# Flamingo block: the fourth attention cut into two half-batches, its first half beside the transform FFN, and the dense units of two FFNs on three PSUM banks

## What was changed

Three things are edited together. The units of FFN 3 and 5 use PSUM banks 4 to 6 in place of 4 to 7, and their weights a ring of three buffers. The third attention puts queries, product with the values, transposed output and projection in bank 7, its scores stay in two other banks, the scores of the next tile are issued right behind the product with the values, and a tile takes three steps in FFN 5 in place of four, so that nothing of it is left behind the eighth unit. The fourth attention is made in two blocks of four tiles with 21 steps each: block 0 beside the second half of FFN 5 (three steps to a unit), block 1 behind it. Its scores use two banks and are made for half of the heads of a tile at a time, with one exponential of 1,024 columns for each half.

Engine by engine, the core of the diff. SyncE, the weights:

```diff
         Kp = kpair[:, 0:KC * B * 2 * S].rearrange("p (c b h s) -> p c b h s", c=KC, b=B, h=2)
 
 
-            for n in range(FF[3]):
-                if n >= 2:
-                    sp.wait_ge(f3["up_lo"], n - 1)
-                    sp.wait_ge(f3["down_lo"], n - 1)
-                sp.dma_start(wring[:, n % 2, 0:W1COLS], w1_in[n % C1]).then_inc(f3[f"land{n % 2}"], 16)
-            for n in range(FF[5]):
-                if n < 2:
-                    sp.wait_ge(f3["up_lo"], FF[3] - 1 + n)
-                    sp.wait_ge(f3["down_lo"], FF[3] - 1 + n)
-                else:
-                    sp.wait_ge(f5["up_lo"], n - 1)
-                sp.dma_start(wring[:, n % 2, 0:W2COLS], w2_in[n % C2]).then_inc(f5[f"land{n % 2}"], 16)
-                if n == 1:
-                    sp.dma_start(sel3, sel3_in).then_inc(s_sel3, 16)
+            for g in range(FF[3] + FF[5]):
+                if g >= 3:
+                    l, n = chunk_of(g - 3)
+                    sp.wait_ge(Fs[l]["up_lo"], n + 1)
+                    if l == 3:
+                        sp.wait_ge(f3["down_lo"], n + 1)
+                l, n = chunk_of(g)
+                src, cols = (w1_in[n % C1], W1COLS) if l == 3 else (w2_in[n % C2], W2COLS)
+                sp.dma_start(ring[g % 3][:, 0:cols], src).then_inc(f3[f"land{g % 3}"], 16)
             sp.wait_ge(f5["up_lo"], FF[5])
+            sp.wait_ge(A[6]["masked"], 16)
+            sp.dma_start(sel3, sel3_in).then_inc(s_sel3, 16)
             for c in range(2):
                 sp.dma_start(wring[:, c, 0:2 * W3COLS], w3_in[c]).then_inc(f7[f"land{c}"], 16)
```

TensorE, the dense units and the steps of the third attention:

```diff
@@ -814,47 +839,44 @@
 
             def up_3(n):
 
-                half, c, k = n // C1, n % 2, n % 4
+                half, c = n // C1, n % 2
                 pe.wait_ge(f3["up_lo"], n + 1)
-                if n >= 2:
-                    pe.wait_ge(f3["h"], n - 1)
-                gate_up(ps[:, 4 + (3 * k) % 4, :], c, 0, half)
                 if n >= 1:
                     pe.wait_ge(f3["act"], n)
-                gate_up(ps[:, 4 + (3 * k + 1) % 4, :], c, 1, half).then_inc(f3["up"], 1)
+                gate_up(ps[:, 4, :], c, 0, half)
                 if n >= 1:
                     pe.wait_ge(f3["mid"], n)
-                mm(ps[:, 4 + (3 * k + 2) % 4, :], sel1[:, (n % C1) * P:(n % C1 + 1) * P],
+                gate_up(ps[:, 5, :], c, 1, half).then_inc(f3["up"], 1)
+                if n >= 1:
+                    pe.wait_ge(f3["h"], n)
+                mm(ps[:, 6, :], sel1[:, (n % C1) * P:(n % C1 + 1) * P],
                    gT[0:3 * EP1, half * HALF:(half + 1) * HALF]).then_inc(f3["cw"], 1)
 
             def gate_5(n):
 
                 pe.wait_ge(f5["x_lo"], 2 * (n // C2) + 2)
                 pe.wait_ge(f5["up_lo"], n + 1)
-                if n == 0:
-                    pe.wait_ge(f3["h"], FF[3] - 1)
-                elif n == 1:
-                    pe.wait_ge(f3["mid"], FF[3])
-                else:
-                    pe.wait_ge(f5["act"], n - 1)
-                gate_up(ps[:, 4 + 2 * (n % 2), :], n % 2, 0, n // C2)
-
-            def linear_5(n):
                 if n == 0:
                     pe.wait_ge(f3["act"], FF[3])
                 elif n == 1:
                     pe.wait_ge(f3["h"], FF[3])
                 else:
                     pe.wait_ge(f5["h"], n - 1)
-                gate_up(ps[:, 5 + 2 * (n % 2), :], n % 2, 1, n // C2).then_inc(f5["up"], 1)
+                gate_up(ps[:, 4 + 2 * n % 3, :], n % 2, 0, n // C2)
+
+            def linear_5(n):
+                if n == 0:
+                    pe.wait_ge(f3["mid"], FF[3])
+                else:
+                    pe.wait_ge(f5["act"], n)
+                gate_up(ps[:, 4 + (2 * n + 1) % 3, :], n % 2, 1, n // C2).then_inc(f5["up"], 1)
...
+            def queries_4(k):
+
+                w = kc(L("wq2"))
+                xT_ready(4, 2 * k + 2)
+                if k == 2:
+                    pe.wait_ge(A[0]["o_read"], NT + 4)
+                elif k % 2:
+                    pe.wait_ge(a["kq_done"], 4 + 2 * k)
+                for c in range(KC):
+                    for i in range(KC):
+                        ins = mm(ps[:, 7, c * D:(c + 1) * D], w[:, i, c * P:(c + 1) * P], xT[:, i, k * D:(k + 1) * D],
+                                 i == 0, i == KC - 1)
+                    ins.then_inc(a["kq_full"], 1)
+
             def attention_4(h, s):
 
+                t0, k0 = 4 * h, 2 * h
                 if s == 0:
                     back_to_tokens(3, h)
-                elif s in (3, 4):
-                    layernorm_T_pair(4, 2 * h + s - 3)
-                elif s == 5:
-                    xT_ready(4, 4 * h + 4)
-                    projection_T(kc(L("wq2")), xT, h, 2 * h)
-                elif 7 <= s < 23:
-                    t, part = 4 * h + (s - 7) // 4, (s - 7) % 4
-                    if part == 0:
-                        scores_4(t)
-                    elif part == 1:
+                if s in (2, 4):
+                    layernorm_T_pair(4, k0 + s // 2 - 1)
+                if s in (3, 5):
+                    queries_4(k0 + (s - 3) // 2)
+                if s == 5:
+                    scores_4(t0)
+                for i in range(4):
+                    t = t0 + i
+                    if s == turn(h, i):
                         pe.wait_ge(a["p_ready"], t + 1)
-                        if t == 0:
+                        if i == 0:
+                            pe.wait_ge(a["kq_done"], 8 + 4 * h)
                             pe.wait_ge(s_piece, PIECES * CLEAN)
+                        else:
+                            pe.wait_ge(A[0]["o_read"], NT + t)
                         PT = P4[:, t % 2, :].rearrange("p (j c n) -> p j c n", j=4, c=KC)
-                        pv(a, t, 2 * h, lambda n, b: PT[:, n % 4, n // 4, b * S:(b + 1) * S], Vp, 8, 34)
-                    elif part == 2:
-                        out_T(a, t, 2 * h + 1, oN4)
-                    else:
-                        out_projection(a, t, 2 * h + 1, L("wo2"), oT4)
-                elif s in (24, 25):
-                    if s == 25:
-                        pe.wait_ge(A[0]["o_read"], NT + 4 * h + 4)
-                    layernorm_T_pair(5, 2 * h + s - 24)
+                        pv(a, t, 7, lambda n, b: PT[:, n % 4, n // 4, b * S:(b + 1) * S], Vp, 8, 34)
+                        if i < 3:
+                            scores_4(t + 1)
+                    if s == turn(h, i) + 1:
+                        out_T(a, t, 7, oN4)
+                    if s == turn(h, i) + 2:
+                        out_projection(a, t, 7, L("wo2"), oT4)
+                if s == turn(h, 3) + 1:
+                    layernorm_T_pair(5, k0)
+                if s == turn(h, 3) + 5:
+                    layernorm_T_pair(5, k0 + 1)
+
```

TensorE, the fourth attention, the calls, and the serial part that goes:

```diff
+            a6 = A[6]
+
+            def project_6(h, kind, k):
+
+                src, w = (ctxT, kc(L("wk3"))) if kind == 0 else (xT, kc(L("wq3")))
+                i = pair6(h, kind, k)
+                if i % 4:
+                    pe.wait_ge(a6["raw"], i)
+                elif h:
+                    pe.wait_ge(a6["o_norm"], 4)
+                else:
+                    pe.wait_ge(A[0]["o_read"], NT + NT)
+                for u in range(2):
+                    for c in range(KC):
+                        ins = mm(ps[:, 7, u * D:(u + 1) * D], src[:, c, tok(4 * h + 2 * k + u)], w[:, c, :], c == 0, c == KC - 1)
+                ins.then_inc(a6["pr_full"], 1)
+
+            def transpose_6(h, kind, k):
+                pe.wait_ge(a6["normed"], pair6(h, kind, k) + 1)
+                if kind:
+                    pe.wait_ge(a6["T_done"], pair6(h, 0, k) + 1)
+                for u in range(2):
+                    src = k6[:, 2 * k + u, :] if kind == 0 else xn[:, 4 * h + 2 * k + u, :]
+                    for c in range(KC):
+                        ins = pe.transpose(ps[:, 2 * h + k, (2 * u + c) * P:(2 * u + c + 1) * P], src[:, c * P:(c + 1) * P], ident)
+                ins.then_inc(a6["T_full"], 1)
+
+            def values_6(h, q):
+
+                w = kc(L("wv3"))
+                if q:
+                    pe.wait_ge(a6["v_done"], 4 * h + 2)
+                else:
+                    pe.wait_ge(a6["raw"], pair6(h, 1, 1) + 1)
+                for i in range(4):
+                    b = 8 * h + 4 * q + i
+                    for r in range(2):
+                        for k in range(KC):
+                            ins = mm(ps[r * S:(r + 1) * S, 7, i * P:(i + 1) * P], ctxT[:, k, b * S:(b + 1) * S],
+                                     w[:, k, r * P:(r + 1) * P], k == 0, k == KC - 1)
+                ins.then_inc(a6["v_full"], 1)
+
+            def scores_6(t, c):
+
+                h = t // 4
+                if t % 4 or c:
+                    pe.wait_ge(a6["p_ready"], 2 * t + c)
+                else:
+                    pe.wait_ge(a6["T_done"], pair6(h, 1, 1) + 1)
+                    pe.wait_ge(a6["masked"], 8 * h + 8)
+                for m, js in enumerate(((0, 2), (1, 3))):
```

(253 more changed lines are left out.)

356 lines of the change are left out of this document (161 added, 195 removed).

## What the kernel has to compute

```python
# x: 16 batches x 64 tokens x 256; context ctx: the same shape; xn = layernorm(x)
# layer 4 (third attention, 16 heads of 16):
q, k = clean(xn @ Wq.T + bq), clean(ctx @ Wk.T + bk)
p = softmax over keys of clamp(q . k) / 4
x += gate * (layernorm(clean(p @ v @ Wo.T + bo)) * residual_scale ...)
# layer 5 (transform FFN): h = silu(xn @ W1.T) * (xn @ W3.T); x += gate * fwht(h) @ W2.T
#   (the Hadamard transform is folded into W2 before)
# layer 6 (fourth attention, 32 heads of 8):
q, k, v = xn @ Wq.T, from ctx @ [Wk; Wv].T
q, k = rmsnorm(q), rmsnorm(k)        # per head
x += gate * softmax(q . k / sqrt(8)) @ v
```

## The kernel as it stood

| what | before |
|---|---|
| time, median of 3 (us) | 903.74 |
| profiled execution (us) | 903.2 |
| its span (us) | 901.3 |
| PE busy | 779.3 us (86%) |
| DVE busy | 586.5 us (65%) |
| ACT busy | 436.1 us (48%) |
| POOL busy | 326.3 us (36%) |

### One profiled run, no edit

The page is one execution under the profiler, slowest core; times in us unless marked ns, Lnnn a source line. Parts: engine busy times, 40 slices in busy tenths (PEclk is TensorE's granted clock), DMA queues, the critical chain, the costliest instruction groups (busy, mean ns, idle before and its releaser), DMA issues.

```text
span 901.3 us, 15183 instructions
## 1 busy us (share of the span) xinstructions
PE 779.3 (86%) x5472; PEld 585.8 (65%) x5472; DVE 586.5 (65%) x1204; ACT 436.1 (48%) x824; POOL 326.3 (36%) x431
## 2 busy tenths in 40 slices
PE   5887769488989999999999988759773999899996
PEld 3666636365667777767777757548663995566764
DVE  4869432763889964765777756645685436388886
ACT  2453111227445655554555434524337323499995
POOL 5101420243785554543444533345320130044430
PEclk9969669669999999989999989869985558999999
DMA  9600000000122222221222300002000000011111
GB/s 361 192 2 1 1 0 1 1 0 19 52 88 88 88 88 89 87 71 56 69 71 71 110 25 24 24 14 69 1 1 1 5 14 12 0 36 35 37 33 47
DMA packets 15958, 44.72 MB, mean 50 GB/s; under 512 B 2008, under 2 KB 3184, under 8 KB 15288
## 3 DMA queue, kind: packets, MB, share of 16 engines
q1 hardware_dynamic: 15752, 42.83, 15.1%
q0 software_dynamic: 144, 1.05, 0.4%
HBM read 42.82 MB, written 1.05 MB: 49 GB/s over the span
## 4 chain that ended last, share of the span: by engine, by line
PE 49%; DVE 23%; ACT 14%; issue 7%; POOL 6%; DMA 1%; ACTq 1%; DVEq 0%; POOLq 0%
PE ps L532 45%; ACT kpair_r L1052 3%; ACT act_s L1347 3%; DVE x L1453 2%; DVE xn L1375 2%; POOL vpair L416 2%; ACT probs_r L1052 2%; DVE st L1456 2%; DVE hid_h_r L1557 1%; DVE hid_h L1676 1%; POOL probs_r L393 1%; DVE mid_t L1669 1%; DVE early L1730 1%; PE ps L549 1%; ACT kpair L1303 1%
## 5 line engine op out<-in xcount | busy, mean ns | idle before, releaser
L532 PE MATMUL ps<-qT_r,probs_r 128*128 128x512 f32 x768 | 230.6, 403 | 10.1 <-POOL probs_r L393 4.3
L532 PEld LDWEIGHTS ps<-qT_r,probs_r 128*128 128x128 f32 x768 | 143.1, 191 | 45.3 <-POOL probs_r L393 8.3
L532 PE MATMUL ps<-probs_r 128*128 128x512 f32 x288 | 116.3, 444 | 8.4 <-DVE hid_h_r L1557 8.1
L393 POOL TENSOR_TENSOR probs_r<-wring,probs_r 128x512 fp32r<-128x512 f32 x72 | 98.7, 1372 | 51.7 <-ACT probs_r L1052 51.0
L1052 ACT ACTIVATE probs_r<-wring 128x512 fp32r<-128x512 f32 (+1 forms) x128 | 67.7, 530 | 56.3 <-PE ps L532 54.0
L532 PE MATMUL ps<-xn_r,probs_r 128*128 128x512 f32 x288 | 90.9, 397 | 0.0
L371 POOL TENSOR_SCALAR ve<-mv 128x1 f32<-128x1 f32 x64 | 16.0, 250 | 202.1 <-DVE mv L1457 197.6
L1557 DVE TENSOR_TENSOR hid_h_r<-hid_h,probs_r 128x512 fp32r<-128x512 f32 x72 | 53.3, 740 | 39.0 <-ACT probs_r L1052 38.6
L1669 DVE TENSOR_TENSOR mid_t<-act_s,ps 128x512 f32<-128x512 f32 x56 | 38.1, 680 | 59.1 <-ACT act_s L1151 58.9
L400 POOL TENSOR_TENSOR probs_r<-wring,probs_r 128x256 fp32r<-128x256 f32 x56 | 44.1, 787 | 89.6 <-ACT probs_r L1052 89.0
L1151 ACT ACTIVATE act_s<-ps 128x512 f32<-128x512 f32 x72 | 43.0, 597 | 58.3 <-PE ps L532 57.8
(11 more groups left out here) (256 smaller groups left out, 1520.3 us busy)
## 6 DMA issues: line engine op xcount, KB each, us to landing
wring<-w_dram SPq DMA_DIRECT2D x56, 384.0 KB, 3.1
wring<-w_dram SPq DMA_DIRECT2D x32, 256.0 KB, 2.6
late<-late_dram SPq DMA_DIRECT2D x1, 5243.0 KB, 28.3
rows<-rows_dram SPq DMA_DIRECT2D x1, 1316.5 KB, 13.4
ctxT<-ctxT_dram SPq DMA_DIRECT2D x2, 512.0 KB, 8.7
x<-x_dram POOLq DMA_DIRECT2D x1, 1024.0 KB, 7.6
ctx<-ctx_dram SPq DMA_DIRECT2D x1, 1024.0 KB
out_dram<-x SPq DMA_DIRECT2D x8, 128.0 KB, 1.9
```

Of the source, the lines that this page charges most:

```text
L393: pool.tensor_tensor(WL[:, n % 2, 0:W2COLS], wring[:, n % 2, 0:W2COLS], WH[:, n % 2, 0:W2COLS], ALU.subtract).then_inc(Fs[l]["up_lo"], 1)
L532: return pe.matmul(o, lhsT, rhs, start=start, stop=stop, skip_group_check=True)
```

## Timing with the edit

Run time went up by 2.4%.

The changed kernel takes 925.28 us (median of 4 runs, 920.24 to 928.57) against 903.89 for the kernel before, which had a fourth run; the ratio is 1.0235, with a 95% interval of 1.0178 to 1.0293. It is slower, and the time lies outside the range that was forecast.

The account below looks back on a forecast made before the run. TensorE was taken to bound the kernel where the change acts, partly by work and partly by waiting in order. 903.7 - 14 + 4 - 1 = about 892 us, 8 times in 10 between 870 and 909.

Parts of the forecast that it names:

- 14 us gained in the third attention: Third attention's second block, beside FFN 5's first half: overlapping tiles take about 14 of 21.4 us idle off, 101 to 87.
- 4 lost in the fourth: Fourth attention with FFN 5's second half: 71 + 66 = 137 us against 29 + 104 = 133, so 4 us lost.
- the one or two us for the tighter banks: Tighter PSUM banks: one or two us more go to them, though the sum subtracts 1.
- the old rate: Block 1's tiles, fourth attention: 23.5 us at the rate of before, ahead of the added waits for exponentials.
- 7 for exponentials that TensorE now waits for: Block 1's tiles: each waits twice for an exponential of 1,024 columns, about 1.1 us; 7 us added.
- 35 had been put: Block 1's preparation: a chain of small operations keeps its latency, so half of the tiles takes 35 us, not 28.
- 71 us from 29: FFN 5's second half with block 0: 29 us dense, 39 less some 7 of attention work, about 10 of stalls.
- 32 us for block 0's matmuls: Block 0 beside FFN 5's second half: half of 78 us of TensorE work, 39, less some 7 for full clock.
- 10 us of stalls: FFN 5's second half with block 0: about 10 us of stalls on top of dense and attention work.
- strongest way to slower: Block 0's steps hold dense units: that half 85 us, block 1 72, third attention gives 8; near 920. Slower: 0.19.
- the few tenths to two us of the forecast: Three banks: perhaps a few tenths lost in FFN 3's second half, and one or two us for tighter banks.

## Afterwards

### Why the prediction was wrong

The forecast was 892 us, with 14 us gained in the third attention and 4 lost in the fourth; the kernel takes 925.28 us, 21 more than before. Of the 33 us between forecast and measurement about 18.5 are the third attention's, which cost 4.5 us where 14 were to be gained, and about 12.5 the fourth's, which lost 16.5 us in place of 4. One more us is a sign: the forecast calls the one or two us for the tighter banks a loss and then subtracts 1; by its own terms the sum is 894 or 895.

**The main cause of the loss is the fourth attention, and in it the form of block 1's tiles.** With the third attention and the dense units changed and the fourth attention left as it was, the kernel was 0.52% slower (4.5 us, 905.17 against 900.66); the fourth attention in two blocks makes up the rest of the 2.35%, some 16 us. Of that, 14 us go when the four tiles of the serial block alone get back their former form: four banks and four row groups for the scores, two buffers for the exponentials, the next tile's scores ahead of the product with the values (907.75 us, ratio 1.0079; the two intervals leave 8 to 20 us). A tile of block 1 took 9.2 us in the changed kernel, and the four tiles with the end of the stage went from 40.7 to 27.5 us. The forecast for these tiles was 23.5 us at the old rate and 7 for exponentials that TensorE now waits for, 31 in all. The 7 was well sized: two exponentials of 1.03 us a tile lie open, 8.2 us for four tiles. The step that failed is the old rate: the scores' matmuls were taken to run as fast as before. With two banks only two row groups of TensorE work at once, and a tile's scores take 3.4 us where the kernel before took 1.5; four groups and four banks gave back 6.8 of the 14 us by themselves (915.1 us). That the whole of block 1 came out near its forecast, 67.5 us for 66, is luck: its preparation took 26.8 us where 35 had been put, and that hid the tiles' 40.7 for 31.

The page "TensorE: Matmul & The Clock Gate" of the Trainium skill says under "Part 3: Packing small matmuls — row/col tiling" that matmuls placed in different row groups of 32 partitions run at the same time. This case agrees with the direction: the same 96 matmuls of a tile took four passes of 0.84 us with two groups and two of 0.93 with four, at a granted clock of 0.50 in both.

**Half of a stage beside dense work saved nothing.** The forecast said that block 0 would bring FFN 5's second half, the dense half, to 71 us from 29: 42 added. On cuts that match, it went from 39.4 to 92.9 us: 53.5 added (49 and 50 in the traces of two kernels that differ from the changed one in block 1 alone), where half of the fourth attention took 49.9 by itself. Of the 53.5, 40.9 are TensorE's busy time (77.54 less 36.65) and 12.6 its idle time. The forecast's 32 us for block 0's matmuls was near (the fourth attention's groups in that stretch add up to 33 us), and so were its 10 us of stalls. What it put at nothing is what block 0 does to the dense work's own clock: it counted the 29 us as they were, at full speed, and the granted clock of the stretch was 0.89, where the dense half alone had 0.94. By windows of 1 us it was 0.50 from 624 to 630 us, from 651 to 657 and from 668 to 671. As an estimate from the two means, that is some 16 us more at half speed and so about 8 us of added busy time, which is what TensorE's 40.9 us have over the 33 of the attention's matmuls; the two kernels that differ in block 1 alone had 0.92 there and 38 us added. No run tested the clock by itself. Nor did the idle time of a chain of small operations vanish because there is dense work next to it: the 12.6 us added are as much as half of the serial attention had (53.60 less 33.12 and 46.10 less 42.47, halved: 12.1). Two stretches of the changed kernel inside the dense half, PE busy first after the length, and the granted clock third from the end, ahead of DMA share and GB/s:

```profile
624.00:634.00 10.00, 9.87 (x54) 8.11 (x56) 3.17 (x6) 1.39 (x3) 1.68 (x2) 0.70 0.08 26
...
648.00:658.00 10.00, 8.90 (x136) 6.39 (x137) 2.71 (x4) 6.87 (x8) 1.90 (x2) 0.66 0.01 2
```

TensorE is busy in both and runs at 0.70 and 0.66 of full speed, in part at 1.2 GHz and in part at 2.4; just ahead of the first it had waited 3.8 us for a dense unit's low part. Not every wait was followed by a fall: from 680 to 692 us it waited several times and the clock stayed at 1.00. The dense stream had TensorE busy 36.65 of 39.4 us, so nothing but the attention's own idle time could be hidden. The forecast's strongest way to slower had the two hold each other up, with 85 us for this half and 920 in all. Its numbers were near, but the cause is not that running together loses: with block 0 moved behind the dense half the kernel took 934.62 us, 13 more. Running side by side pays, but it pays 8 to 13 us and not 29, and the form that made it possible cost as much: block 0 by itself took 63.5 us, where half of the fourth attention before took 49.9.

ScalarE may add to this. While block 0 ran beside the dense units (85.6 us, 606.8 to 692.4) it made 12 table loads of 1.28 us, since each dense unit's SiLU stands between exponentials and square roots; the kernel before had two from the dense half to the end of the fourth attention. The changed kernel's groups on ScalarE, busy us and mean ns behind the bar:

```profile
L1252 ACT ACT_TABLE_LOAD x6 | 7.7, 1283 | 0.1
L1442 ACT ACT_TABLE_LOAD x4 | 5.1, 1283 | 0.7 <-PE ps L557 0.7
...
L1391 ACT ACT_TABLE_LOAD x2 | 2.6, 1283 | 0.0
```

Two of the loads lie on the chain that ended last (641.87 and 677.22 us), and 0.76 us of a third (679.13); what the loads cost in all was not measured by itself. The first of them in the chain, behind a copy and ahead of a dense unit's SiLU:

```profile
640.70 1.15 ACT kpair L1410
...
641.87 1.28 ACT L1252
...
643.16 0.61 ACT act_s L1252
```

The page "ScalarE: Activation LUTs" of the Trainium skill gives about 1,283 ns for a load and 2.66 us for a switch of table sets with the drain, under "What ACT_TABLE_LOAD costs"; the trace agrees on the first and not on the second: from the end of the copy (641.85) to the start of the SiLU (643.16) it is 1.31 us.

**The third attention gave nothing.** The forecast took 14 us off by shorter turns, earlier scores and a bank of its own for the output side. By itself this part, with its banks, cost 4.5 us, and TensorE's idle time in FFN 5's first half stayed at 21.8 us (before 21.3). This is the largest miss of the forecast. The step that failed is the reading of idle time as slack between steps: a tile is a chain through TensorE, VectorE, ScalarE and GpSimd of about 12 us, and the four products with the values still spread over 37.4 us in three steps a tile, against 38.0 in four. The wait behind the eighth unit (7.8 us) did go, but it came back as waits for the dense units' own low parts, 18.6 us where 4.2 had been, because VectorE makes them behind the tile's steps. What of the gain reached unit 8's first matmul is 1.5 us (82.9 for 84.4), and FFN 3's second half lost 3 us. Packing the same chains into fewer units moved the wait.

**Three banks in place of four cost little or nothing alone** (902.05 us, ratio 1.0015, interval from -0.5 to +3.3 us), which fits the few tenths to two us of the forecast. Together with the third attention's new steps, FFN 3's second half took 3.2 and 3.3 us longer (in the kernel with this part alone and in the changed one), with 4.0 us of waits of the linear product for VectorE's product with SiLU, of which the kernel before has none.

**What was right, and what erred the other way:** the direction of the loss in the fourth attention was right, its size of 4 us was not. Block 1's preparation was put at 35 us, because a chain keeps its latency, and took 26.8, half of 53.6: splitting the batch cost no latency there.

What stays open is the 2 us between the fourth attention's 16 and the 14 of the tiles, which is within the noise of both, and how block 0's stretch divides into work and waits: leaving out two thirds of its score matmuls took 4.5 us of TensorE's time away and shortened the stretch by 2.9 us, less than it varies by with its program untouched (81.1 to 85.6 us). Block 0 with four banks could not be tried, since FFN 5 accumulates in two of them.

### What to carry to other kernels

Before a stage is put beside a dense one, take from the trace what the dense stretch leaves free on the busiest engine: only the other stage's idle time can be hidden, never its work, and here that was 12 us against a form of the stage that cost more. When PSUM banks are taken away from packed small matmuls, count the row groups that can still work at once, since each writes a bank of its own here, and what now waits for an eviction that ran beside something before. A chain that sets the length of a tile is not shortened by giving it fewer steps; look for where the wait reappears.

### What was not expected of the hardware

The same 96 matmuls of 32 partitions and 64 columns per tile took 3.4 us with two row groups in two banks and 1.9 us with four in four, at the granted clock of 0.50. And TensorE's lost clock shows as busy time, not as idle: beside block 0 the granted clock fell to 0.70 and 0.66 over 10 us in which TensorE was busy 9.87 and 8.90.
